# First attention: other operations and steps for y and z, a split root and an earlier swap; second: a count for each half of the scores

## The edit

In the first attention the fourth swap of pairs is issued ahead of the load of a stack; GpSimd computes the first norm's root at tick 7 and the second's at tick 12 (both were at tick 7); y is computed at ticks 10, 12, 13, 16 and z at 16, 17, 18, 20. In both attentions the normalising operation has three operands (`scalar_tensor_tensor`, with the root as a broadcast tile) in place of two scalars (`tensor_scalar`), and z in the first attention is a `tensor_tensor`. In the second attention the halves of a score unit have a semaphore each, in both directions between TensorE and VectorE.

```diff
@@ -69,12 +69,13 @@
 QT_ORDER = (0, 1, 3, 2)
 PV_LAG = 3
 STATS_TICK = {True: 3, False: 4}
-APPLY_TICK = {True: (9, 10, 13, 14), False: (15, 16, 17, 18)}
-AGAIN_TICK = (15, 16, 16, 18)
+APPLY_TICK = {True: (10, 12, 13, 16), False: (15, 16, 17, 18)}
+AGAIN_TICK = (16, 17, 18, 20)
 COS_LAG, ROPE_LAG, ADD_LAG = 2, 4, 5
 HIGH_LAG = 6
 LOW_LAG = {True: 7, False: 2}
 SCALE_TICK = {True: 7, False: 9}
+SCALE_AGAIN_TICK = 12
 FIRST_TICK, LATE_TICK = 19, 3
 RES_TICK = {True: (21, 23, 25, 27), False: (19, 20, 21, 22)}
 LHALF = L // 2
@@ -309,6 +310,7 @@
         v_proj, v_ready = sem("v_proj"), sem("v_ready")
         first_ready, late_ready = sem("first_ready"), sem("late_ready")
         s_done, max_done = sem("s_done"), sem("max_done")
+        half_scored, half_done = (None if rotary else sem(n) for n in ("half_scored", "half_done"))
         m_turned, m_copied, m_high, m_low = sem("m_turned"), sem("m_copied"), sem("m_high"), sem("m_low")
         st_done, exp_done, pv_done = sem("st_done"), sem("exp_done"), sem("pv_done")
         o_copied, o_turned, denom_done, unit_done = sem("o_copied"), sem("o_turned"), sem("denom_done"), sem("unit_done")
@@ -472,9 +474,9 @@
                     save_item(b + 1, 1)
                     if not rotary:
                         save_item(b + 1, 2)
-                    load_stack(b + 1, 0, 0, at(b, TICKS, 8))
                     if rotary:
                         swap_pairs(b + 1, 3)
+                    load_stack(b + 1, 0, 0, at(b, TICKS, 8))
                     if not rotary and only(b, -1):
                         load_table(1)
                 if ok(b):
@@ -549,6 +551,9 @@
                 pool.tensor_tensor(var_eps[:, 0, :], mv[:, :, 1], eps4[:, :], ALU.add).then_inc(eps_added, 1)
                 pool.wait_ge(eps_added, at(p, norms, 1))
                 pool.tensor_tensor(rstd[:, 0, :], var_eps[:, 0, :], power4[:, :], ALU.pow).then_inc(rstd_done, 1)
+
+            def norm_scale_again(p):
+
                 if rotary:
                     pool.wait_ge(rstd_done, at(p, norms, 1))
                     pool.tensor_tensor(var_half[:, :], mv[:, :, 1], rstd[:, 0, :], ALU.mult).then_inc(var_halved, 1)
@@ -645,6 +650,8 @@
                         place_first_values(b + 1)
                     if s == SCALE_TICK[rotary] and ok(b + 2):
                         norm_scale(b + 2)
+                    if rotary and s == SCALE_AGAIN_TICK and ok(b + 2):
+                        norm_scale_again(b + 2)
                     if only(b, -2) and s == CONST_TICK:
                         pool.wait_ge(const_loaded, n_const)
                     if s in RES_TICK[rotary] and ok(b + 2):
@@ -674,8 +681,9 @@
                     since(dve, res_made, at(p, NT, 0))
                     if not rotary:
                         since(dve, zt_done, at(p, DT, 0))
-                dve.tensor_scalar((y if rotary else z)[:, t, :], x_in[:, t, :], mv[:, t, 0:1], rstd[:, 0, t:t + 1],
-                                  ALU.subtract, ALU.mult).then_inc(normed, 1)
+                dve.scalar_tensor_tensor(out=(y if rotary else z)[:, t, :], in0=x_in[:, t, :], scalar=mv[:, t, 0:1],
+                                         in1=rstd[:, 0, t:t + 1].to_broadcast([P, D]), op0=ALU.subtract,
+                                         op1=ALU.mult).then_inc(normed, 1)
 
             def norm_again(p, t):
 
@@ -683,7 +691,8 @@
                     dve.wait_ge(rstd_done, at(p, norms, 2))
                     since(dve, zt_done, at(p, DT, 0))
                 dve.wait_ge(normed, at(p, norms * NT, t + 1))
-                dve.tensor_scalar(z[:, t, :], y[:, t, :], rstd[:, 1, t:t + 1], None, ALU.mult).then_inc(normed, 1)
+                dve.tensor_tensor(z[:, t, :], y[:, t, :], rstd[:, 1, t:t + 1].to_broadcast([P, D]), ALU.mult)\
+                    .then_inc(normed, 1)
 
             def rope_sine(p, i):
 
@@ -707,19 +716,20 @@
                     since(dve, m_turned, at(p, 4, 2 * t + g - 1))
                 if not rotary and isinstance(p, int) and p == 0 and s % 8 == 0:
                     dve.wait_ge(table_loaded[2 * t + g], 16)
-                dve.wait_ge(s_done, n + 1)
                 if rotary:
+                    dve.wait_ge(s_done, n + 1)
                     dve.tensor_reduce(out=top[:, g, :].rearrange("p (f c) -> p f c", f=2)[:, :, col],
                                       in_=s_ps[:, :, 0:keys_of(qt)], op=ALU.max, axis=AX.X)\
                         .then_inc(max_done, 1)
                 else:
-                    dve.sem_inc(gate, 1)
                     for f in range(2):
+                        dve.wait_ge((half_scored, s_done)[f], n + 1)
+                        dve.sem_inc(gate, 1)
                         ins = dve.tensor_tensor_reduce(
                             out=s_ps[:, f, :], in0=s_ps[:, f, :],
                             in1=table[:, HT * t + 2 * hp + f, P * qt:P * qt + L], scale=1.0, scalar=-3.0e38,
                             op0=ALU.add, op1=ALU.max, accum_out=top[:, g, HT * f + col:HT * f + col + 1])
-                    ins.then_inc(max_done, 1)
+                        ins.then_inc((half_done, max_done)[f], 1)
 
             def max_low(p, t, g):
                 dve.wait_ge(m_high, at(p, 4, 2 * t + g + 1))
@@ -792,6 +802,7 @@
                             statistics(b + 2, t)
                         if ok(b + 2) and s == APPLY_TICK[rotary][t]:
                             norm_apply(b + 2, t)
+                    for t in range(NT):
                         if ok(b + 2) and rotary and s == AGAIN_TICK[t]:
                             norm_again(b + 2, t)
                     if rotary:
@@ -988,13 +999,16 @@
                 keys = keys_of(qt)
                 if s % 8 == 0:
                     pe.wait_ge(stack_loaded[t][hp // 2], at(p, 64, 64))
-                since(pe, max_done, n)
+                if rotary:
+                    since(pe, max_done, n)
                 for f in range(2):
+                    if not rotary:
+                        since(pe, (half_done, max_done)[f], n)
                     rows = slice(64 * f, 64 * f + SROWS)
                     ins = pe.matmul(s_ps[:, f, 0:keys], q_stack[t][rows, hp, qt * P:(qt + 1) * P],
                                     k_stack[t][rows, hp, 0:keys], start=True, stop=True, skip_group_check=True)
-                if not rotary:
-                    ins.then_inc(s_done, 1)
+                    if not rotary:
+                        ins.then_inc((half_scored, s_done)[f], 1)
 
             def mask_score(b, s):
 
```

## The computation

```python
x = x + attn_a(layernorm(x))   # 16 heads of 16; norms its input again; rotary q, k; causal softmax; adds its input too
x = x + ffn(layernorm(x))      # gate, up, down with 704 hidden, blockwise FP4 rounding of operands
x = x + attn_b(layernorm(x))   # 16 heads of 16, bias by distance, full softmax
x = x + ffn(layernorm(x))
```

## Baseline

| quantity | value |
|---|---|
| time, median of 3 runs | 3540.09 us (3533.83 to 3541.3) |
| profiled execution: its own time / its span | 3542.2 / 3540.5 us |
| busy: TensorE, VectorE, ScalarE, GpSimd | 3214.2, 2659.4, 2004.6, 1057.5 us |
| mean granted TensorE clock | 0.945 of full speed |
| score maxima of the second attention, first to last start | 1771.4 to 2909.5 us |

### Its profile

The page is one execution under the profiler, slowest core; times in us unless marked ns, Lnnn a source line. Parts: engine busy times, 40 slices in busy tenths (PEclk is TensorE's granted clock), DMA queues, the critical chain, the costliest instruction groups (busy, mean ns, idle before and its releaser), DMA issues. The chain is left out here.

```text
span 3540.5 us, 63713 instructions
## 1 busy us (share of the span) xinstructions
PE 3214.2 (91%) x18086; PEld 1902.1 (54%) x18086; DVE 2659.4 (75%) x5842; ACT 2004.6 (57%) x3049; POOL 1057.5 (30%) x1253
## 2 busy tenths in 40 slices
PE   5989999999997899999779999999999986999999
PEld 3555555555554577777433444444444433777776
DVE  2566666666755899999367888888888864999997
ACT  1445555555544233333158999999999983333333
POOL 4455555655532122222211121112111100222222
PEclk8799999999997999999769999999999987999999
DMA  5455555555541111111353444444444410111111
GB/s 145 127 142 143 145 155 144 159 143 154 152 124 34 39 44 44 46 49 44 117 155 104 123 132 114 111 131 123 113 116 132 119 40 30 48 47 47 44 44 42
DMA packets 257681, 351.20 MB, mean 99 GB/s; under 512 B 25808, under 2 KB 148560, under 8 KB 257616
## 3 DMA queue, kind: packets, MB, share of 16 engines
q1 hardware_dynamic: 257616, 350.40, 35.1%
HBM read 180.43 MB, written 150.99 MB: 94 GB/s over the span
## 5 line engine op out<-in xcount | busy, mean ns | idle before, releaser
L718 DVE CUSTOM_DVE_ANT_0 b_s_ps<-b_s_ps,b_table 128x512 f32<-128x512 f32 x1024 | 690.0, 715 | 212.1 <-PE b_s_ps L994 191.6
L712 DVE TENSOR_REDUCE a_top<-a_s_ps 128x2 f32<-128x256 f32 (+3 forms) x512 | 421.8, 824 | 260.7 <-PE a_s_ps L1005 260.1
L868 ACT ACTIVATE a_probs<-a_st_ps 128x1024 f32<-128x1024 f32 (+3 forms) x512 | 356.5, 699 | 345.5 <-PE a_st_ps L1026 344.5
L857 ACT ACTIVATE b_st_ps<-b_table 128x1024 f32<-128x1024 f32 x512 | 523.9, 1023 | 10.5
L868 ACT ACTIVATE b_probs<-b_st_ps 128x1024 f32<-128x1024 f32 x512 | 516.5, 1009 | 17.6 <-PE b_st_ps L1026 15.8
L1458 PE MATMUL f_down<-wd_t,f_h_t 128*128 128x256 f32 x1536 | 362.6, 386 | 34.5 <-DVE f_x_out L1333 32.8
L1229 POOL TENSOR_TENSOR f_h_dq<-f_h_q,f_h_scale 128x704 f32<-128x704 f32 x128 | 177.5, 1387 | 674.2 <-DVE f_h_q L1307 674.2
L1389 ACT ACTIVATE f_h_bowl<-f_h_norm 128x704 bf16<-128x704 f32 x128 | 101.1, 790 | 464.3 <-DVE f_h_norm L1320 464.3
L1435 PE MATMUL f_gate<-wgu_t,f_z_t 128*128 128x352 f32 x1024 | 348.2, 463 | 5.2 <-ACT f_z_t L1378 3.0
L1439 PE MATMUL f_up<-wgu_t,f_z_t 128*128 128x352 f32 x1024 | 345.9, 460 | 0.0
L1458 PEld LDWEIGHTS f_down<-wd_t,f_h_t 128*128 128x128 f32 x1536 | 288.6, 191 | 97.6 <-DVE f_x_out L1333 49.7
(11 more groups left out here) (178 smaller groups left out, 5470.0 us busy)
## 6 DMA issues: line engine op xcount, KB each, us to landing
qk_rows<-a_parts SPq DMA_DIRECT2D x192, 256.0 KB
qk_rows<-b_parts SPq DMA_DIRECT2D x192, 256.0 KB
a_q_stack<-qk_rows SPq DMA_DIRECT2D x128, 192.0 KB, 3.5
a_k_stack<-qk_rows SPq DMA_DIRECT2D x128, 192.0 KB, 4.4
b_q_stack<-qk_rows SPq DMA_DIRECT2D x128, 192.0 KB, 4.0
b_k_stack<-qk_rows SPq DMA_DIRECT2D x128, 192.0 KB, 4.7
a_swapped<-a_plain SPq DMA_DIRECT2D x128, 128.0 KB, 3.3
a_x_in<-in_x SPq DMA_DIRECT2D x16, 512.0 KB, 5.4
```

The lines of the kernel that those rows point to most:

```text
L712: dve.tensor_reduce(out=top[:, g, :].rearrange("p (f c) -> p f c", f=2)[:, :, col], in_=s_ps[:, :, 0:keys_of(qt)], op=ALU.max, axis=AX.X)\
L718: ins = dve.tensor_tensor_reduce(out=s_ps[:, f, :], in0=s_ps[:, f, :], in1=table[:, HT * t + 2 * hp + f, P * qt:P * qt + L], scale=1.0, sc ...
L857: act.activation(st_ps[s % 2][:, :, :], table[:, head:head + 2, P * kt:P * kt + L], ACT.Copy)\
L868: act.activation(probs[:, ko % 2, 2 * pr:2 * pr + 2, first:L], st_ps[s % 2][:, :, first:L], ACT.Exp, scale=SCALE if rotary else 1.0).then_ ...
```

## Forecast, written ahead of the run

TensorE was taken to set the pace in the first attention, ScalarE in the second. From 3540 us, 16 us for the three-operand form and 15 us for the half counts came off: about 3510 us, between 3485 and 3537.

## On the chip

The kernel now needs 2.8% less time.

The changed kernel takes 3443.11 us (median of 4 runs, 3434.37 to 3445.91) against 3540.7 us for the kernel before on the same chip: ratio 0.9724, 95% interval 0.9702 to 0.9745. The profiled execution took 3445.9 us, its span 3444.2 us.

| mark | before | after | gained |
|---|---|---|---|
| first feed-forward part begins (end of the first attention) | 1173.9 us | 1106.7 us | 67 us |
| score maxima of the second attention, first to last start | 1138.1 us | 1109.1 us | 29 us |

The account below looks back on a forecast made before the run.

Parts of the forecast that it names:

- The earlier swap gets nothing: First attention: the earlier fourth swap acts on a transfer, so it was credited with no gain.
- 63 us in all is the most: First attention: TensorE idles 3.9 us in each of 16 items, the most to gain without shortening its own work.
- The three-operand form escapes GpSimd's interference: First attention: y falls from 1238 to about 410 ns; a third credited to TensorE, about 1 us an item, 16 us.
- The split root gets nothing: First attention: splitting the root acts on GpSimd, so it was credited with no gain.
- The turn-taking in the second attention: Second attention: counts for each half remove most of the alternation between TensorE and VectorE; credited a third, 15 us.
- the 48 us that were named as the bound: Second attention: ScalarE's idle time over the stage, 38 x 1139/900 = 48 us, bounds what the counts can show.

## Looking back

### Why the prediction was wrong: the swap that it gave nothing carried the first attention

The direction was right and the size was not: 3510 us forecast, with 3485 as the lower end, and 3443 measured. The main cause of the outcome is the earlier issue of the fourth swap. Alone on the kernel before it took 3492 us instead of 3538 (ratio 0.986, 0.9803 to 0.9918); with everything but the swap the changed kernel took 3529 us against 3541 before (ratio 0.9955). The counts for the halves are the second cause, with a ratio of 0.994 by themselves.

- **"The earlier swap gets nothing", because it acts on a transfer.** This is the step that failed. The swap is a transfer, but VectorE takes its work in a fixed order and stood up to 4.40 us for it at the sine product of the rotation; the copy of the values behind it held the bank that TensorE needed, and TensorE stood up to 3.73 us. From 180 to 960 us VectorE waited 43.2 us for the swap and TensorE 20.8 us behind that copy. The prediction had taken VectorE's idle time (it is 68% busy) for slack; a part of it was this wait. The swap was late because the sync engine, in the item that was read, stood 3.3 us at the stack load that was queued ahead of it. The change of two lines in that queue took 44 us from the first attention, for which the sum had 16 us in all.
- **"63 us in all is the most", from TensorE's idle share in one stretch of 140 us.** The first attention gave 67. From 180 to 960 us TensorE idled 7.1%, not 6.2%, so the stretch was one of the better ones. And a bound from idle time leaves out the clock: behind a 3.73 us wait it was granted at 0.50 for 4.1 us and at 0.73 for 4.0, and the mean from 180 to 960 us was 0.97, against 1.00 after. An item of that part took 64.1 us before, not 63.3, and takes 59.7 after. By the shares of the 780 us (55.0 and 16.5 us idle), TensorE's idle time in an item fell from 4.5 to 1.3 us and its busy time, with the same work at the higher clock, from 59.6 to 58.4 us. By estimate that is 52 us of idle time and 19 us of busy time over 16 items; the start and the end of the block, which are not steady, give a little of it back.
- **"The three-operand form escapes GpSimd's interference", 16 us.** It does not escape, and with the swap late it gave no time. Alone in the old steps it left y at 844 ns in the median and up to 1504, and the kernel took 1.0029 of the time before (1.0001 to 1.0057). With the old form back in the new steps y took 406 ns and the time stayed at the changed kernel's ratio (0.9724); what the form is worth beside the early swap is told below. Where a y and a GpSimd sum start together, one waits for the other: y took 1.50 instead of 0.47 us, or GpSimd 1.72 instead of 1.27 us. The Trainium skill, "SBUF — State Buffer", section "Who interferes with whom", states that a VectorE instruction with two SBUF inputs contends with a GpSimd instruction that reads SBUF, and that the order of issue decides who blocks. The three-operand form has two such inputs (x and the broadcast root), and both measured cases agree with the first sentence. The 1.50 us agrees with the second as well; in the case of the 1.72 us GpSimd is recorded as starting 0.11 us ahead and still pays, so the records do not show that rule.
- **"The split root gets nothing".** Right, taken by itself: alone it gave 1.0012 (0.9982 to 1.0042), though TensorE's 12.6 us of waits for the causal selection went. With both roots back at one tick in the changed kernel the waits returned (12.2 us); the time, with a ratio of 0.972 (0.9686 to 0.9755), is too coarse to show them, and the trace does: 13 items of the steady part, from one turn of the heads to the same turn 13 items on, took 784.6 instead of 775.5 us. Here the waits that went became time only once the longer wait beside them, that for the swap, was gone.
- **The turn-taking in the second attention, "I credit a third, 15 us".** The mechanism was right and the term was mis-sized: the score maxima span 29 us less in the changed kernel, 32 us with the counts alone, two thirds of the 48 us that were named as the bound. By the time alone, ratio 0.994 (0.9914 to 0.9965), the counts are worth 21 us (12 to 30). TensorE's weight loads waited 31.7 instead of 120.9 us for VectorE in 900 us, and ScalarE's idle time fell from 38.2 to 24.0 us; now the weight loads wait 105.0 instead of 51.8 us for ScalarE there.

The swap alone gave 44 of the 67 us. The remaining 23 come from root, form and steps once the swap is early, and the traces give each a like share. Thirteen items of the steady part, counted so, took 833.0 us before, 799.7 us with the swap alone and 775.5 us with the whole change. With the root put back alone they took 784.6 us, with the form put back alone 784.4 us, and with the old steps put back alone 785.4 us: some 9 to 10 us for each. In each of the three one wait of TensorE is back: 12.2 us for the causal selection, 11.1 us behind the value copies, 11.4 us for the score maxima. The end of the first attention hides this (1104.4, 1103.2 and 1109.0 us, against 1106.7), because from 90 to 180 us the granted clock was 1.00, 1.00 and 0.90 in these executions and 0.80 in that of the changed kernel.

What stays open: these shares rest on one profiled execution of each kernel. The times, with ratios of 0.972 (0.9686 to 0.9755), 0.9724 (0.9687 to 0.976) and 0.9769 (0.9732 to 0.9806) against 0.9724 (0.9702 to 0.9745), can't settle parts so small, and for the steps allow anything between nothing and some 35 us.

### What to carry to other kernels

An engine that is a third idle, as VectorE here, can still set the pace, when its idle time is a wait in the middle of a fixed order: look at what the longest single waits of the bounding engine hang on, and follow them through the engine in between to the queue that issues the transfer. Moving one issue ahead of a blocked one can be worth more than shorter instructions, and those ahead of such a wait gave nothing here until it was gone. A bound from idle time is too low where the granted clock falls behind the waits; read the clock of these stretches as well. And compare small parts by equal work in a stretch at the same granted clock, not by where a block ends.

### What the runs showed of the hardware that was not expected

- With the form alone, a y that started 0.05 us after a GpSimd sum took 1.50 us, and a GpSimd subtraction that a y followed by 0.11 us took 1.72 instead of 1.27 us while the y took its 0.47: either engine can be the one that pays.
- After 3.73 us without a matmul TensorE's granted clock was 0.50 for the next 4.1 us, and four transposes took 1.11 instead of 0.66 us. Around a wait of 1.72 us in a later item it stayed at 1.00.
- The same code started at different clocks: in the first attention, unchanged by the counts for the halves, TensorE was granted 0.78 from 90 to 180 us in one execution and 0.98 in another.
